# One output-sum product for both channel halves in a recurrent scan kernel

**Trace summary.** One profiled execution on the slowest core, in us unless ns is written; L12 is line 12 of the kernel. 1 busy time (PEld: TensorE's weight loads), 2 busy tenths in 40 slices (PEclk: granted clock), 3 DMA queues, 4 the chain that ended last, 5 costly groups with the idle time before them and its releaser, 6 DMA issues.

```text
span 1233.4 us, 24470 instructions; the slowest of 8 cores (1225.8 to 1233.4 us)
## 1 busy us (share of the span) xinstructions
PE 1076.8 (87%) x8294; PEld 880.9 (71%) x8294; DVE 1069.7 (87%) x3548; ACT 672.3 (55%) x1624; POOL 866.9 (70%) x1160
## 2 busy tenths in 40 slices
PE   2557899999999899989999899989999898998973
PEld 2445777786778777877778777877778676876852
DVE  2888889999999989999999999998999998587348
ACT  1355563765655665756466565567376565763022
POOL 0035788787887878787887878777877888788400
PEclk9857798999999999999899998999999999999987
DMA  9310101010010101010110101010101101010440
GB/s 296 106 46 1 35 21 46 25 34 29 14 44 15 41 21 46 25 42 20 33 37 15 47 3 51 19 42 20 42 25 33 29 14 44 3 51 16 133 141 34
DMA packets 80989, 53.64 MB, mean 43 GB/s; under 512 B 51808, under 2 KB 77536, under 8 KB 80224
## 3 DMA queue, kind: packets, MB, share of 16 engines
q1 hardware_dynamic: 80864, 52.08, 14.9%
HBM read 41.77 MB, written 10.29 MB: 42 GB/s over the span
## 4 chain that ended last, share of the span: by engine, by line
PE 43%; DVE 37%; issue 7%; POOL 6%; ACT 5%; DMA 1%; DVEq 0%; SPq 0%; POOLq 0%; ACTq 0%
PE ps_f L1691 13%; PE ps_a L1691 10%; PE ps_h L1691 9%; PE ps_u L1691 8%; DVE ring L1668 5%; DVE t_kk L1651 4%; DVE ps_u L1657 3%; PE ps_s L1691 2%; DVE scores L1296 2%; DVE pairs L1282 2%; POOL t_dvk L775 2%; POOL zr L750 2%; DVE oh L1380 2%; DVE scores L1301 1%; DVE sel L1305 1%
## 5 line engine op out<-in xcount | busy, mean ns | idle before, releaser
L775 POOL TENSOR_TENSOR t_dvk<-ring,decay 128x384 f32<-128x384 f32 x256 | 231.9, 906 | 172.1 <-DVE ring L1668 172.1
L1691 PE MATMUL ps_u<-t_kk,cst 128*128 128x384 f32 x512 | 230.6, 533 | 62.0 <-DVE t_kk L1651 61.4
L1691 PEld LDWEIGHTS ps_f<-zr,cst 128*128 128x128 f32 x2048 | 242.8, 192 | 16.5 <-issue 2.1
L1691 PE MATMUL ps_f<-zr,cst 128*128 128x96 f32 x2048 | 246.2, 276 | 1.2 <-DVE zr L1425 1.2
L1657 DVE TENSOR_TENSOR ps_u<-ps_u,behind 128x384 f32<-128x384 f32 x256 | 142.3, 556 | 74.9 <-PE ps_u L1691 74.3
L750 POOL TENSOR_TENSOR zr<-ring,r_t 128x256 f32<-128x256 f32 x252 | 198.8, 803 | 0.0
L781 POOL TENSOR_TENSOR t_dvk<-t_dvk,vk 128x128 f32<-128x128 f32 x256 | 160.6, 627 | 24.8 <-POOL t_dvk L775 0.9
L882 ACT ACTIVATE oh_a<-iota_e,neg_hi 80x128 f16<-80x128 f16 x512 | 162.0, 388 | 0.0
L1691 PEld LDWEIGHTS ps_u<-t_kk,cst 128*128 128x128 f32 x512 | 84.4, 195 | 98.0 <-DVE t_kk L1651 87.6
L1691 PEld LDWEIGHTS ps_h<-xh,wdown 128*128 128x128 f32 x1024 | 132.5, 205 | 14.9 <-ACT gh L1024 3.0
L1651 DVE TENSOR_TENSOR t_kk<-ring,ps_k 128x384 f32<-128x384 f32 x256 | 139.7, 546 | 3.8
(11 more groups left out here) (272 smaller groups left out, 1962.3 us busy)
## 6 DMA issues: line engine op xcount, KB each, us to landing
vk<-v_scratch SPq DMA_DIRECT2D x128, 128.0 KB
x_in<-in_x SPq DMA_DIRECT2D x16, 256.0 KB, 3.3
wdown<-in_down SPq DMA_DIRECT2D x1, 4096.0 KB, 25.8
wup<-in_up SPq DMA_DIRECT2D x1, 4096.0 KB, 37.2
wdown<-kept SPq DMA_DIRECT2D x3, 960.0 KB, 9.1
cst<-in_params SPq DMA_DIRECT2D x1, 2651.5 KB, 11.8
kept_v<-xxx SPq DMA_DIRECT2D x16, 128.0 KB, 1.9
kept<-yr SPq DMA_DIRECT2D x30, 64.0 KB, 2.0
```

The source lines that it names most:

```text
L775: gp.tensor_tensor(v(t_dvk, 0, *STATE), state_after(j - 1), of_step(decay[turn.par], j), ALU.mult).then_inc(s_pd, 1)
L1691: return te.matmul(o, lhs, rhs, start=first, stop=last)
```

**Starting point.**

| what | value |
|---|---|
| time, median of 3 runs | 1233.74 us (1232.84 to 1234.47) |
| the profiled execution's own time | 1235.13 us |
| its span on the slowest core | 1233.4 us |
| spans of the 8 cores | 1225.8 to 1233.4 us |
| busy over the span: TensorE, VectorE, GpSimd, ScalarE | 1076.8, 1069.7, 866.9, 672.3 us |
| busy in 600 to 1100 us: TensorE, VectorE | 466.2, 457.3 of 500 us, granted TensorE clock 0.97 |
| matmuls `ps_f<-zr`, 128x96 | 2048, busy 246.2 us, mean 276 ns |
| share of the chain of waits, `ps_f` on TensorE | 13% |
| VectorE's multiply into `ps_u`, idle before it on TensorE | 74.3 us in all |

**Reference program.**

```python
def step(S, inp):                       # for each of 2048 tokens, 16 heads of N = 16
    r_, w_, k_, v_, kk_, b_ = inp
    sab = jnp.einsum('bhvk,bhk->bhv', S, kk_)
    S = S * jnp.exp(w_)[:, :, None, :] + sab[..., None] * b_[:, :, None, :] + v_[..., None] * k_[:, :, None, :]
    y = jnp.einsum('bhvk,bhk->bhv', S, r_)
    return (S, y)
...
x = x + s * silu(experts(xn))           # s: y normed, plus a bonus, times a gate, projected
```

**Patch.** The readout's moving operand and its output take both halves of the channels in one access pattern of 6 x 32 columns in place of 3 x 32. The 16 products of a pair of quarters then do what 32 did, and `Y_AT` has about half the counts at the same steps. The waits for the halves' products in `zr` now both stand ahead of the first one.

```diff
--- before.py
+++ after.py
@@ -108,9 +108,9 @@
 TILE_NORM_AT = 4
 AHEAD_FROM, AHEAD = 4, 3
 
-Y_AT = ({14: (0, 12), 15: (0, 8), 16: (0, 4), 18: (0, 8), 19: (1, 6), 21: (1, 12), 23: (1, 14)},
-        {16: (0, 10), 17: (0, 8), 18: (0, 6), 19: (0, 8), 21: (1, 14), 23: (1, 18)},
-        {12: (0, 10), 13: (0, 11), 14: (0, 11), 17: (1, 32)})
+Y_AT = ({14: (0, 6), 15: (0, 4), 16: (0, 2), 18: (0, 4), 19: (1, 3), 21: (1, 6), 23: (1, 7)},
+        {16: (0, 5), 17: (0, 4), 18: (0, 3), 19: (0, 4), 21: (1, 7), 23: (1, 9)},
+        {12: (0, 5), 13: (0, 5), 14: (0, 6), 17: (1, 16)})
 
 NORM_AT = (7, 12)
 ROOT_AT = (7, 14)
@@ -1904,18 +1904,17 @@
 
                 if pair == 0 and rows[0] == 0:
                     need(pe, s_yr, r)
-                for i_ in rows:
-                    m, row = divmod(i_, N)
-                    if row == 0:
-                        last = r == rounds - 1 and pair == 1
+                if rows[0] == 0:
+                    last = r == rounds - 1 and pair == 1
+                    for m in range(HALVES):
                         pe.wait_ge(s_z[m], QUARTERS * r + 2 * pair + 2 - last)
-                        if last:
-                            pe.wait_ge(s_last_k, m + 1)
-                            pe.wait_ge(s_last_z, m + 1)
-                    i = mm(v(ps_f, m * KINDS * OT + pair * 2 * SS, (OT, KINDS), (1, 2 * SS)),
-                           c_("spread", N - 1 - row, (1, P)),
-                           v(zr, m * ZH + row * OT + pair * 2 * SS, (ZK, KINDS), (1, 2 * SS)), row == 0, row == N - 1)
-                if rows[-1] == HALVES * N - 1:
+                    if last:
+                        pe.wait_ge(s_last_k, HALVES)
+                        pe.wait_ge(s_last_z, HALVES)
+                for row in rows:
+                    i = mm(v(ps_f, pair * 2 * SS, (OT, HALVES * KINDS), (1, 2 * SS)), c_("spread", N - 1 - row, (1, P)),
+                           v(zr, row * OT + pair * 2 * SS, (ZK, HALVES * KINDS), (1, 2 * SS)), row == 0, row == N - 1)
+                if rows[-1] == N - 1:
                     i.then_inc(s_y, 1)
 
             def rows_at(r, at):
```

**Predicted.** VectorE and TensorE, both nearly full, take turns in one chain per step, and VectorE bounds the gain from below. Terms 10 + 4 + 1.9 + 1, about 17 us off 1233.7, gave 1217 us, range 1199 to 1229.

**Effect.** The edit saved 1.0% of the run time.

The changed kernel takes 1220.1 us against 1233.7 us, a ratio of 0.9896 (95% interval 0.9878 to 0.9914): 13.7 us faster. The prediction said 1217.

What follows compares the result with a forecast made beforehand.

Steps and rivals of the forecast that it cites:

- The price of a product: Readout products into `ps_f`: 0.11 us at 96 columns, about 0.163 at 192, taking 60 us off TensorE over the kernel.
- How much of it reaches the end: Of TensorE's 60 us, at most 43 us through waits on `ps_f`; VectorE, seldom idle on TensorE, bounds it from below.
- waits of VectorE that it had counted: VectorE's waits after readouts shrink, some 0.7 us a round, 10 us over 15 rounds.
- knock-on: Further gains where neither of the two engines' waits shows, put at 4 us.
- Joined waits within the rounds: Waiting for both halves at once costs nothing, as GpSimd finishes over 3 us before the second pair's readout begins.
- The last round: TensorE alone is late there; its three readouts of 64 instructions give back 1.9 us.
- The closing readout: Readout at the end shrinks from 7.36 us to about 5.3 but waits about 1 us longer: net gain 1 us.
- The strongest rival: In the steps, moved TensorE blocks make `t_kk` and `ps_u` meet worse: half a per cent lost, 1240 us; slower 0.03.

**Why the prediction was right about the rounds, and wrong about the end.**

**The cause of the gain.** The change made the kernel 13.7 us faster (1233.7 to 1220.1 us, ratio 0.9896) because it took about 53 us of TensorE time (14/16 of 60 us, reckoned from the distance of the products) out of the 14 rounds after the first, and these got 14.0 us shorter (943.0 to 929.0 us, median of the cores). With the same halved number of instructions and weight loads but 256 moving columns each, which puts TensorE's time back, the rounds took 939.8 us and the kernel 1233.3. So at least 10.8 of the 14.0 us are TensorE time and not the number of instructions; what the other 3.2 us are was not settled.

**The price of a product: right.** The prediction took it that at 96 columns the weight load sets the pace (0.11 us), and from 128 up the columns do, which gives 0.163 us for 192. The timeline shows 14 in 2.44 us, 0.162 from one to the next. On the page TensorE's busy time fell by 42.4 us, less than the 57.4 us of these products, as other products took longer; why they did was not tested. The Trainium skill, in "TensorE: Matmul & The Clock Gate", section "LDWEIGHTS (loading the stationary operand)", puts a load at its columns over 1.2, which makes an estimate of 107 ns for 128; the 0.11 us between products of both 96 and 128 columns agrees. That the weight load is what holds them at 0.11 us is inferred from this; no run changed the load.

**How much of it reaches the end: right, in part by luck.** Of 60 us saved the prediction let 10 through by waits of VectorE that it had counted, and 4 by knock-on, and 14 were measured in the 14 rounds. The 4 us were a guess without a row behind it, so that the exact match is luck. The mechanism was the one given: VectorE takes turns with TensorE and is nearly full, and what came off is its idle time, 70 us in these rounds before and 55 after. After the change the chain of waits runs through VectorE for 55% of the span (37% before) and TensorE waits 89.9 us for `t_kk` (62.0 before). The gain sits in few steps. Averaged over cores and turns of 32 steps, three steps with or right behind a readout, the eighth, sixteenth and nineteenth intervals between states, got 0.76, 0.49 and 0.83 us shorter, and the ninth gave 0.52 us back, of 2.0 us a turn in all. Taking work off VectorE in the changed kernel (nine tenths of the comparing and multiplying in the experts' codes), 25 us in these rounds, made them 26.9 us shorter, with the granted clock at 0.99 in place of 0.97. Taking a further 64 us off TensorE, by leaving out seven of the sixteen products of each readout, left them at 928.9 us in the median; they were 3 us shorter at best, and 18 us longer on the slowest core, where the clock fell to 0.93. So VectorE paces the changed kernel; whether it did before, no run shows. The Trainium skill, in "Perfetto Trace Analysis", section "Identifying the Most-Contended Engine", says to optimize the engine with the highest occupancy first, but to judge TensorE's headroom by model FLOP utilization and by how long its weight loads are busy, and not by its matmul busy time. The trace agrees: before the change, in 500 us, TensorE's matmuls were busy for 466 us and looked fuller than VectorE at 457, but its weight loads were busy for only 385, and 53 us less of TensorE work gave 14.

**Joined waits within the rounds: right.** The change makes TensorE wait for both channel halves ahead of the first product. The prediction said that this costs nothing within the rounds, as GpSimd is done 3 us earlier. With the joined waits alone in the kernel before, the 14 rounds took 943.0 us, unchanged.

**The last round: not refuted.** 1.9 us were forecast, 1.5 measured (53.8 to 52.3 us, medians); but the cores of the changed kernel lie 3 us apart here (51.0 to 54.1 us), so that this agreement says little.

**The closing readout: wrong, the step that failed.** This is the last readout, behind the last state. The prediction took it from 7.36 us down to 5.3, minus 1 us for the longer wait, a gain of 1 us. Instead the stretch from the last state to the end grew from 69.2 to 71.4 us. The 1 us of wait was there (TensorE idle for 2.18 us in place of 1.17), but on seven of eight cores the readout then took 7.12 us, not 5.3. The step priced the products at full clock; behind the longer gap 3.4 us of them ran at half of it, 1.2 GHz in place of 2.4 (granted clock 0.86 over 12 us, 1.00 before), which is the 7.12 - 5.44 = 1.7 us. Two runs show the part of the gap. With the joined waits put alone into the kernel before, the closing readout took 8.98 us on all cores in place of 7.36, and the kernel 1236.0 us (ratio 1.0018). With products of no use filling most of the gap in the changed kernel, it took 5.44 us on all cores. The gap alone does not decide it: with less work on VectorE the readout followed the same gap and took 5.44 us on seven of eight cores. In the changed kernel wait and clock together cost 0.8 us more than the smaller work gained (9.30 against 8.53 us).

**The rest of the end, and what stays open.** The other 1.4 of these 2.2 us come later in the closing part, and the prediction had nothing there. On core 0, where the closing part grew by 2.9 us, 0.8 of them in wait and readout, three groups of four products behind the readout were slower: one into `ps_u` took 1.05 us in place of 0.75, the one into `ps_s` 1.71 in place of 1.42, and the one into `ps_k` 1.71 in place of 0.86, together 1.4 us. Near the end VectorE waited 0.75 us for `ps_s`, for which it had not waited before. The slower products fell into a stretch at 1.2 GHz that lasted nearly 14 us on all eight cores, where before it lasted about 10 us on six cores and nearly 14 on two. Those two cores of the kernel before took 71.0 us from the last state to the end, the six 69.0 to 69.3. With only the closing readout put back as it was, the low stretch was still the long one on seven of eight cores, and the closing part took 70.8 us. So this is not the readout's form; what decides between the two lengths was not settled.

**The strongest rival** (blocks moved so that `t_kk` and `ps_u` meet worse, 1240 us) did not happen: VectorE's multiply into `ps_u` kept its time (556 and 555 ns), and its waits for `ps_u` fell, if only from 74.9 to 67.3 us.

Sum as forecast: 10 + 4 + 1.9 + 1 = 17 us. As measured: 14.0 + 1.5 - 2.2, and 0.3 lost before the second round, 13.0 us by the medians of the traces, 13.7 by the times.

**What to carry to other kernels.**

Here float32 products with different stationary matrices followed each other no faster with 96 moving columns than with 128 (0.11 us); joining two of 96 into one of 192 (0.162 us) took about a quarter of their time (busy 246.2 to 188.8 us). Price what reaches the end from the other engine in the chain: with VectorE busy for 91% of the time, 53 us of TensorE work gave 14, and a second cut of 64 us gave nothing in the median and at most 3. Ask of each wait that a join moves to the front how long the engine then idles: once, at the end, 1 us of added idle time cost up to 1.7 us more in clock.

**What the runs showed of the hardware.**

- A gap of about 2.2 us of TensorE ahead of the closing readout was followed by a fall of the clock within that readout (18 to 64 matmul instructions) in some cases and not in others: on 8 of 8 cores with the joined waits alone, 7 of 8 in the changed kernel, 5 of 8 with 256 columns, 1 of 8 with less work on VectorE, 0 of 8 with seven of the sixteen products left out. A gap of 1.17 us was followed by such a fall on none of 16 (the kernel before, and the changed kernel with only its closing readout done as before), one of 0.44 us on none of 8. What else decides was not settled.
- Taking work off TensorE can make its products slower. With seven of the sixteen products of each readout left out, the granted clock between 600 and 1100 us fell from 0.97 to 0.93 on the slowest core, and its 14 rounds took 946.8 us, more than before any change (943.0). With work taken off VectorE it was 0.99.
- The cores of one program, with the same work, differed in that run by 21 us in the 14 rounds (925.7 to 946.8), where in the kernel before they lay within 2 us.
